# A graph-network layer on one core: layer 2 of the second node tile in turned form, and GpSimd's elementwise work moved beside VectorE's statistics

## The diff under test

Tile r = 2 gets the turned layer 2 as well: `hid_hi`, `hid_lo` and `xt` exist per tile, ScalarE casts two more halves, VectorE subtracts two more, TensorE issues six fp32r matmuls of 512 columns where it issued eight float32 ones of 128 columns (the records show each of these as two). The result and its store take the same form as for r = 1, and the second `xt` tile is loaded from DRAM for every pair. GpSimd's `xb` addition is gone. In a joint step GpSimd first waits until VectorE has ended the step before (`agg_lo_set`), then makes `ea_lo`, sets the row numbers and issues the gathers; before, the order was row numbers, gathers, `ea_lo`, `xb`, with no such wait. ScalarE casts `ea_hi` at the start of the step.

```diff
 # GpSimd
             def joint_step(e, j):
+                pool.wait_ge(agg_lo_set, tile_no(2, j) + 1)
+                if e + 1 < EG:
+                    low_ea(e + 1)
                 set_dst(e)
                 if e + 2 < EG:
                     gather(e + 2)
-                if e + 1 < EG:
-                    low_ea(e + 1)
-                if j + 1 < NJ:
-                    keep_x(2, j + 1, True)
 # TensorE
-                layer2_turned(j, turn + 1)
+                layer2_turned(1, j, turn + 1)
                 if j + 1 < NJ:
                     turn_nodes(2, j + 1)
                     sum_window(2, j + 1)
-                layer2(2, turn + 2)
+                layer2_turned(2, j, turn + 2)
 # ScalarE
             def joint_step(e, j):
                 turn = edge_turn(e, True)
                 more = j + 1 < NJ
+                if e + 1 < EG:
+                    high_ea(e + 1, True)
                 if more:
                     normalise(1, j + 1, True)
...
-                hidden_turned(j, turn + 1, 0)
-                if e + 1 < EG:
-                    high_ea(e + 1, True)
-                hidden_turned(j, turn + 1, 1)
-                high_hidden(j, turn + 1, 0, before_node(1, j, True))
-                hidden(2, turn + 2, 0, before_node(2, j, True))
-                high_hidden(j, turn + 1, 1, before_node(1, j, True))
-                hidden(2, turn + 2, 1, before_node(2, j, True))
+                hidden_turned(1, j, turn + 1, 0)
+                hidden_turned(1, j, turn + 1, 1)
+                high_hidden(1, j, turn + 1, 0, before_node(1, j, True))
+                hidden_turned(2, j, turn + 2, 0)
+                high_hidden(1, j, turn + 1, 1, before_node(1, j, True))
+                hidden_turned(2, j, turn + 2, 1)
+                high_hidden(2, j, turn + 2, 0, before_node(2, j, True))
                 if more:
                     high_nodes(1, j + 1, True)
                 if e + 1 < EG:
                     high_edges(e + 1)
+                high_hidden(2, j, turn + 2, 1, before_node(2, j, True))
                 edge_highs(e, True)
 # VectorE
                 if more:
                     mark(1, j + 1)
-                low_hidden(j)
+                low_hidden(1, j)
                 if more:
                     low_nodes(1, j + 1)
                 if e + 1 < EG:
                     low_edges(e + 1)
                 edge_results(e, True)
                 if more:
                     mark(2, j + 1)
+                low_hidden(2, j)
                 edge_rests(e)
                 node_results(1, j, True)
...
-                if r == 1:
-                    dve.wait_ge(xt_loaded[j % 2], 16 * (j // 2 + 1))
...
-                    return
-                dve.wait_ge(xb_set[r], j + 1)
-                nc.vector.tensor_tensor(res[r][:, :, :], tiled(l2_ps[turn % 2]), xb[r][j % 2][:, :, :], ALU.add).then_inc(results, 1)
+                dve.wait_ge(xt_loaded[r][j % 2], 16 * (j // 2 + 1))
+                nc.vector.scalar_tensor_tensor(out=res[r][:, :], in0=l2_ps[turn % 2][:, :], scalar=b2_turned[:, 0:1],
+                                               in1=xt[r][j % 2][:, :], op0=ALU.add, op1=ALU.add).then_inc(results, 1)
 # SyncE
-                load_xt(j + 1, True)
+                for r in (1, 2):
+                    load_xt(r, j + 1, True)
```

More of the change, by code:

```diff
@@ L32, in gnn_program @@
     EPS = 1e-5
-    LOADS = 16 * (3 + C)
+    LOADS = [16 * (3 + C), 16 * (2 + C)]
     FIRST = 3
@@ L40, in gnn_program @@
     ST = 4 * T
-    LIMIT = G * (FIRST - 1) - G // 2 + P
+    LIMIT = G * (FIRST - 2) + P
     assert RUN * P == EP and NT * G == NP_ROWS and NT == 2 * NJ and NJ == EG and FIRST % 2 == 1
@@ L61, in gnn_program @@
         b1 = [sb("b1e", [P, C]), sb("b1n", [P, C])]
-        b2 = [sb("b2e", [P, D]), sb("b2n", [P, D])]
+        b2 = sb("b2e", [P, D])
         w2hi = sb("w2n_hi", [P, C, D], F32R)
@@ L66, in gnn_program @@
         b2_turned = sb("b2_turned", [P, 1])
-        hid_hi = sb("hid_hi", [P, C, G], F32R)
-        hid_lo = sb("hid_lo", [P, C, G], F32R)
-        xt = [sb(f"xt{b}", [P, G]) for b in range(2)]
+        hid_hi = [None] + [sb(f"hid_hi{r}", [P, C, G], F32R) for r in (1, 2)]
+        hid_lo = [None] + [sb(f"hid_lo{r}", [P, C, G], F32R) for r in (1, 2)]
+        xt = [None] + [[sb(f"xt{r}{b}", [P, G]) for b in range(2)] for r in (1, 2)]
         ident = sb("ident", [P, P])
@@ L125, in gnn_program @@
         xin = [None] + [[sb(f"xin{r}{b}", [P, T, D]) for b in range(3)] for r in (1, 2)]
-        xb = [None] + [[sb(f"xb{r}{b}", [P, T, D]) for b in range(2)] for r in (1, 2)]
         win = [None] + [sb(f"win{r}", [P, T, ROW]) for r in (1, 2)]
         hot = [None] + [sb(f"hot{r}", [P, T, P], BF16) for r in (1, 2)]
-        res = [None] + [sb(f"res{r}", [P, T, D]) for r in (1, 2)]
+        res = [None] + [sb(f"res{r}", [P, G]) for r in (1, 2)]
         edge_ps = [ps(f"edge_ps{s}", [P, G]) for s in range(2)]
@@ L185, in gnn_program @@
         hid_set = sem("hid_set")
-        hid_hi_set = sem("hid_hi_set")
-        hid_lo_set = sem("hid_lo_set")
+        hid_hi_set = [None] + [sem(f"hid_hi_set{r}") for r in (1, 2)]
+        hid_lo_set = [None] + [sem(f"hid_lo_set{r}") for r in (1, 2)]
         w2hi_set = sem("w2hi_set")
@@ L190, in gnn_program @@
         b2_loaded = sem("b2_loaded")
-        xt_loaded = [sem(f"xt_loaded{b}") for b in range(2)]
+        xt_loaded = [None] + [[sem(f"xt_loaded{r}{b}") for b in range(2)] for r in (1, 2)]
         l2_done = sem("l2_done")
@@ L283, in load_weights @@
                 sp.dma_start(w2[n][:, :, :], weight2.rearrange("(c p) n -> p c n", p=P)).then_inc(loaded[n], 16)
-                sp.dma_start(b2[n][:, :], bias2.unsqueeze(0).to_broadcast([P, D])).then_inc(loaded[n], 16)
+                if n == 0:
+                    sp.dma_start(b2[:, :], bias2.unsqueeze(0).to_broadcast([P, D])).then_inc(loaded[n], 16)
             def load_ea(e):
@@ L292, in load_x, with load_xt @@
                 wait(sp, normed[r], (j - 2) * T)
-                if r == 2:
-                    wait(sp, xb_set[r], j - 2)
                 sp.dma_start(xin[r][j % 3][:, :, :], tile_of(x_tiles, tile_no(r, j))).then_inc(x_loaded[r][j % 3], 16)
-            def load_xt(j, fast):
+            def load_xt(r, j, fast):
                 if j > 1:
-                    sp.wait_ge(results, node_turn(1, j - 2, fast) + 1)
-                sp.dma_start(xt[j % 2][:, :], x_turned[j * P:(j + 1) * P, :]).then_inc(xt_loaded[j % 2], 16)
+                    sp.wait_ge(results, node_turn(r, j - 2, fast) + 1)
+                t = tile_no(r, j)
+                sp.dma_start(xt[r][j % 2][:, :], x_turned[t * P:(t + 1) * P, :]).then_inc(xt_loaded[r][j % 2], 16)
             def store_rel(e, fast):
@@ L335, in store @@
                 sp.wait_ge(results, node_turn(r, j, fast) + 1)
-                sp.dma_start(tile_of(out, tile_no(r, j)), res[r][:, :, :]).then_inc(stored[r], 16)
+                t = tile_no(r, j)
+                sp.dma_start(out[t * P:(t + 1) * P, :], res[r][:, :]).then_inc(stored[r], 16)
             sp.dma_start(src_all[:, :], src_cols).then_inc(idx_loaded, 16)
@@ L352, in _ @@
             sp.dma_start(b2_turned[:, :], ea_b2.unsqueeze(1)).then_inc(b2_loaded, 16)
-            load_xt(0, True)
+            for r in (1, 2):
+                load_xt(r, 0, True)
             def edge_step(e, last, fast):
@@ L388, in pair_step @@
                     store(2, j - 1, fast)
-                if j + 1 < NJ:
-                    load_xt(j + 1, fast)
+                for r in (1, 2):
+                    if j + 1 < NJ:
+                        load_xt(r, j + 1, fast)
                 for r in (1, 2):
@@ L420, in set_dst @@
                 nc.gpsimd.tensor_copy(rel_row[b][:, :, AT], dst_f[:, e * T:(e + 1) * T]).then_inc(dst_set, 1)
[L422 to L427, removed]
             def low_ea(e):
@@ L463, in edge_step @@
                     gather(e + 2)
-                if last:
-                    pool.wait_ge(loaded[1], LOADS)
-                    keep_x(2, 0, fast)
                 if FIRST < e + 1 < EG:
@@ L559, in layer1, with layer2, layer2_turned @@
                 last.then_inc(l1_done, 1)
-            def layer2(r, turn):
+            def layer2(turn):
                 pe.wait_ge(hid_set, C * (turn + 1))
                 wait(pe, results, turn - 1)
-                w = w2[min(r, 1)]
                 for k in range(T):
                     for c in range(C):
-                        last = nc.tensor.matmul(l2_ps[turn % 2][:, k * P:(k + 1) * P], hid[r][:, c, k * P:(k + 1) * P],
-                                                w[:, c, :], start=(c == 0), stop=(c == C - 1))
+                        last = nc.tensor.matmul(l2_ps[turn % 2][:, k * P:(k + 1) * P], hid[0][:, c, k * P:(k + 1) * P],
+                                                w2[0][:, c, :], start=(c == 0), stop=(c == C - 1))
                 last.then_inc(l2_done, 1)
-            def layer2_turned(j, turn):
```

(77 more changed lines are left out.)

19 lines of the change are left out of this document (8 added, 11 removed).

## What the kernel has to compute

```python
h = relu(layernorm(x))                                  # per node, eps 1e-5
rel = relu([h[src], h[dst], edge_attr] @ re_w1 + re_b1) @ re_w2 + re_b2
agg = segment_sum(rel, dst, num_segments=50000)
upd = relu([h, agg] @ ea_w1 + ea_b1) @ ea_w2 + ea_b2
return x + upd
```

## The kernel as it stood

| | before |
|---|---|
| time, median of 3 runs | 937.26 us (936.28 to 939.46) |
| profiled execution | span 935.1 us |
| busy share of the span | TensorE 96%, VectorE 93%, ScalarE 69%, GpSimd 64% |
| 400 to 500 us | TensorE 99.42 us, VectorE 97.34 us, ScalarE 72.47 us, GpSimd 67.73 us; granted clock 1.00, DMA share 0.64 |
| the chain that ended last | TensorE 73%, VectorE 19%, ScalarE 3% |
| result of r = 1 / of r = 2 on VectorE | 744 / 691 ns, mean of 22 each (400 to 800 us) |
| `hid_hi` cast on ScalarE | 0.62 us, two per step |
| `xb` on GpSimd | mean 2346 ns, 49 times |
| `ea_lo` on GpSimd | mean 1320 ns, 45 times |
| one gather on GpSimd | means 994 and 1016 ns, 392 in all, about 1.27 us from start to start |

### One profiled run, no edit

The page is one execution under the profiler, slowest core; times in us unless marked ns, Lnnn a source line. Parts: engine busy times, 40 slices in busy tenths (PEclk is TensorE's granted clock), DMA queues, the critical chain, the costliest instruction groups (busy, mean ns, idle before and its releaser), DMA issues.

```text
span 935.1 us, 20272 instructions
## 1 busy us (share of the span) xinstructions
PE 900.8 (96%) x5960; PEld 777.1 (83%) x5960; DVE 868.6 (93%) x2255; ACT 646.0 (69%) x1278; POOL 595.3 (64%) x551
## 2 busy tenths in 40 slices
PE   4879999999999999999999999999999999999987
PEld 3658888888888888888888888888888888888876
DVE  6889999999999999999999999999999999999763
ACT  1357777767767777776776777777677677777754
POOL 7785776776677677676666757767766776772210
PEclk8979999999999999999999999999999999999999
DMA  7254666666576566666657656665665665665442
GB/s 215 73 145 135 189 191 184 168 206 183 168 212 185 166 195 194 181 177 196 181 166 210 186 166 183 195 188 172 199 184 169 202 193 166 191 196 160 139 147 88
DMA packets 121302, 164.67 MB, mean 176 GB/s; under 512 B 18912, under 2 KB 71008, under 8 KB 121184
## 3 DMA queue, kind: packets, MB, share of 16 engines
q1 hardware_dynamic: 108640, 137.58, 48.4%
q0 software_dynamic: 12544, 25.72, 10.7%
HBM read 117.76 MB, written 45.46 MB: 175 GB/s over the span
## 4 chain that ended last, share of the span: by engine, by line
PE 73%; DVE 19%; ACT 3%; SPq 2%; issue 2%; DMA 1%; DVEq 0%; ACTq 0%
PE l_ps L552 26%; PE l_ps L567 14%; PE l_ps L557 13%; PE agg_ps L517 6%; PE edge_ps L500 4%; DVE h L846 4%; PE node_ps L508 3%; DVE st L805 2%; PE l_ps L576 2%; PE l_ps L577 2%; PE l_ps L580 2%; DVE lo L853 2%; DVE st L810 2%; DVE hid_lo L877 1%; DVE rel_row L886 1%
## 5 line engine op out<-in xcount | busy, mean ns | idle before, releaser
L410 POOL DMA_INDIRECT gath<-in_x,dst_all x196 | 194.8, 994 | 59.7 <-issue 59.7
L410 POOL DMA_INDIRECT gath<-in_x,src_all x196 | 199.2, 1016 | 52.7 <-issue 51.2
L708 ACT ACTIVATE h<-xin,shift,rs 128x128 f32<-128x128 f32 x392 | 165.1, 485 | 0.0
L433 POOL TENSOR_TENSOR ea_lo<-ea_in,ea_hi 128x512 fp32r<-128x512 f32 x45 | 59.4, 1320 | 163.3 <-ACT ea_hi L663 163.3
L846 DVE TENSOR_SCALAR h<-gath,rs,shift 128x128 f32<-128x128 f32 x392 | 155.2, 470 | 2.0 <-DVE shift L837 0.3
L552 PE MATMUL l_ps<-hi,w1n_hi 128*128 128x512 f32 x392 | 155.3, 396 | 0.8 <-ACT hid L694 0.8
L552 PE MATMUL l_ps<-hi,w1n_lo 128*128 128x512 f32 x392 | 154.8, 395 | 0.0
L426 POOL TENSOR_TENSOR xb<-xin,b2n 128x512 f32<-128x512 f32 x49 | 115.0, 2346 | 36.9 <-DVE res L900 36.9
L557 PE MATMUL l_ps<-lo,w1n_hi 128*128 128x512 f32 x392 | 123.2, 395 | 0.0
L877 DVE TENSOR_TENSOR hid_lo<-hid,hid_hi 128x512 fp32r<-128x512 f32 x98 | 100.8, 1060 | 9.3 <-ACT hid_hi L700 9.3
L689 ACT ACTIVATE hid<-l_ps,b1e 128x512 f32<-128x512 f32 x98 | 66.7, 681 | 57.3 <-PE l_ps L557 57.3
(11 more groups left out here) (110 smaller groups left out, 1966.2 us busy)
## 6 DMA issues: line engine op xcount, KB each, us to landing
win<-rel_rows SPq DMA_DIRECT2D x392, 98.0 KB, 2.1
xin<-in_x_tiles SPq DMA_DIRECT2D x98, 256.0 KB
out<-res SPq DMA_DIRECT2D x98, 256.0 KB, 3.4
rel_rows<-rel_row SPq DMA_DIRECT2D x49, 392.0 KB, 2.5
ea_in<-in_ea_t SPq DMA_DIRECT2D x49, 256.0 KB, 3.2
xt<-in_x_turned SPq DMA_DIRECT2D x49, 256.0 KB, 4.6
gath<-in_x,src_all POOLq DMA_INDIRECT x196, 2.6
gath<-in_x,dst_all POOLq DMA_INDIRECT x196, 2.7
```

The source lines that it names most:

```text
L410: nc.gpsimd.indirect_dma_start(gath[b][:, s, k, :], None, x, bass.IndirectOffsetOnAxis(ap=idx[:, e * T + k:e * T + k + 1], axis=0)).then_i ...
L433: nc.gpsimd.tensor_tensor(ea_lo[e % 2][:, :], ea_in[e % 2][:, :], ea_hi[e % 2][:, :].bitcast(F32), ALU.subtract).then_inc(ea_lo_set, 1)
L708: last = nc.scalar.activation(h[r][:, k, :], xin[r][j % 3][:, k, :], ACT.Identity, bias=shift[j % 2][:, b:b + 1], scale=rs[j % 2][:, b:b + 1])
```

## Measured

Change in run time: +6.0%.

The changed kernel takes 994.5 us (993.4 to 995.0) against 936.8 us, a ratio of 1.0605, 95% interval 1.0585 to 1.0625. It is 58 us slower; 13 us less were forecast.

The account below looks back on a forecast made before the run. TensorE's instruction stream was taken to bound the step, with VectorE just behind. 937.3 - 13.7 (layer 2 swap) + 1 (last pair) gave 924.5, and 924 us with a smoother TensorE order; range 917 to 936.

Parts of the forecast that it names:

- the step is TensorE's instruction stream: Long joint stage: TensorE, busy 99.4 of 100 us, sets the step of about 17.9 us; VectorE about 0.5 us behind.
- the swap of layer 2: TensorE, second tile: turned form 1.48 us instead of 1.76, saving 0.28 us in each of 49 steps, 13.7 us in all.
- VectorE changes by +1.41 and about -1.9 us per step: VectorE: added subtractions and result cost 1.41 us; fewer GpSimd collisions return most of 1.9 us; net minus 0.5 us per step.
- ScalarE gets two casts and has 27% idle: ScalarE: two added casts of 0.62 us, set against 27% idle time; no cost entered in the sum.
- The strongest way to a slower kernel: GpSimd's 1.3 us subtraction holds up VectorE's statistics, gathers come late; step grows some 0.4 us, about 955 us; slower 0.09.
- the turned chain of the last pair: End of the kernel: the last pair's chain in turned form is longer by about 1 us.

## Looking back

### Why the prediction was wrong

The main cause: the two subtractions added to VectorE, and to a smaller part a cast added to ScalarE, lie on a loop through VectorE, ScalarE and TensorE that had almost no slack, while all that the change saves lies outside it. The loop runs from VectorE's row of low parts up to the end of the statistics (`spread`), through ScalarE's square root and the hidden cast behind it, through TensorE's layer 1 of the node tiles and the transposes, to ScalarE's high part and back to VectorE's low part. The step grew from 17.95 to 19.12 us, in nearly all of 46 joint steps. Leaving out the two subtractions gave 49 of the 58 us back (945.4 us). Moving one small instruction of ScalarE, the square root, behind the two hidden casts that stood behind it gave 55 of them back with all of the work still done (939.4 us, step 17.69 us).

Point by point:

- That the step is TensorE's instruction stream, with VectorE about 0.5 us per step behind it, was true of the kernel before: in its joint steps TensorE had four waits, of 0.4 us at most.
- That the swap of layer 2 takes 0.28 us out of each step, all of it on the path: the size was right. The turned form took 1.49 us against 1.76, and with the loop out of the way the median step fell by 0.26 us. That it lies on the path was wrong for the changed kernel, where layer 2 is not in the loop and TensorE waited 1.16 us in each step.
- That VectorE changes by +1.41 and about -1.9 us per step and so stays behind TensorE: here the prediction failed. Both terms were nearly right as sums. The added work was about 1.25 us (2 x 0.60 from start to start, and 0.05 for the new result); `hid_lo` fell from 1051 to 690 ns and `h` from 488 to 359 ns, 1.75 us per step for two and eight of them; and VectorE's total does fit. But a sum over an engine does not tell where in the step the terms stand. The added subtractions stand in VectorE's unbroken row between the low part of the node features and `spread`; from one to the other it was 10.7 us before (510.30 to 503.05 plus one step) and 11.7 us after (500.46 to 512.20). The relief stands after `spread`, in `h` and in `hid_lo` of the first tile, where VectorE then waits for ScalarE: 1.20 us ahead of the next low part. The gain became idle time, the cost went into the loop.
- What closed the loop was an order on ScalarE that no total shows: the square root, which waits for `spread`, stands ahead of a hidden cast whose input was ready some 1.8 us earlier, and TensorE waits for that cast. The order was the same in the kernel before, but there the cast had ended about 0.3 us before TensorE needed it (504.15 against 504.41 in one step). With the square root moved by one place the loop closed through the next cast and the time was still 968.6 us; only behind that one, too, did it open. That step of the kernel before:

```profile
503.05 0.18 DVE L829 TENSOR_TENSOR spread<-square,total 128x16 f32<-128x16 f32 x1
503.27 0.31 ACT L657 ACTIVATE sd<-spread,eps 128x16 f32<-128x16 f32 x1 [0.70 <-DVE spread L829]
503.48 0.67 ACT L689 ACTIVATE hid<-l_ps,b1e 128x512 f32<-128x512 f32 x1
504.41 0.39 PE L552 MATMUL l_ps<-hi,w1n_hi 128*128 128x512 f32 x1
510.30 0.68 DVE L859 SCALAR_TENSOR_TENSOR lo<-node_ps,hi 128x512 fp32r<-128x512 f32 x1
```

- That ScalarE gets two casts and has 27% idle is harmless as a sum; but one of them stands ahead of the high part that VectorE waits for, at 518.43. Moving it past that high part alone gave 7.5 us (987.0 us).
- The strongest way to a slower kernel was said to be that GpSimd holds up the statistics and the gathers come late, 955 us. Neither happened. The statistics took 278 ns beside `ea_lo`, VectorE waited for no gather, and with GpSimd's order put back the kernel took 997.3 us. The Trainium skill, "SBUF — State Buffer", section "Who interferes with whom", has it that a VectorE instruction with at most one SBUF input, outside the two-port modes, does not contend with GpSimd, while one with two SBUF inputs does against a GpSimd instruction that reads SBUF. The traces agree on both: 278 ns for the statistics, 288 at most, and up to 1770 ns, with a median of 679, for `hid_lo` in the kernel before, beside GpSimd's elementwise work.
- That the turned chain of the last pair costs about 1 us was too little for the end. The stretch from the last reciprocal on grew by 5.0 us (38.8 to 43.8). TensorE's waits in it add up to 10.0 us, against 5.1 before: 6.1 against 4.1 for the window marks, which stand behind the added subtractions of the second tile, 2.2 against 0.8 for a hidden cast behind the square root, and 1.2 that is new for a high part. For some 3 us of it TensorE ran at the lower of its two clocks, 1.2 GHz (granted 0.50 from 975 to 977 us, after 2.48 us idle). With the loop opened the end is as long, and that is one reason why that kernel is level with the one before and not faster: 0.26 us x 46 = 12 us would be there to save, 4.9 us were in hand at the last reciprocal but one, and 5.3 us went in the stretch behind it. What each of these would give back was not measured by a run of its own.

The Trainium skill, "Perfetto Trace Analysis", section "Optimization Strategy", advises to find the gaps on the engine that is being optimised and the semaphore that ends each one. That reading, of the waits of the kernel after (TensorE for ScalarE's hidden cast, 51.8 us), led straight to the loop. The trace of the kernel before had next to no gap on TensorE; what had to be looked at there was the slack of 0.3 us.

### What to carry to other kernels

When engines work in a ring, with each one's step waiting for another's, add the cost to the ring and not to the engine: follow the chain from an instruction to the same one a step later, through every semaphore and every in-order neighbour, and see whether the added work stands on it and the saved work does too. An engine with 27% idle time can close such a ring by order alone, if an instruction that waits for a late result stands ahead of one that others wait for. After taking such an instruction off the ring, look for the next place at which it closes; here one place further gave back 26 of the 58 us, and behind the next cast too it was 55.

### What the runs showed of the hardware

With GpSimd's half of the change on the kernel before, a VectorE instruction of 16 elements per partition (`shift`, two inputs in SBUF) took 1.27 us beside a GpSimd addition of 512 elements per partition, against 0.17 us without it. It ended with the GpSimd instruction (511.08 + 1.27 against 511.03 + 1.29), so here the collision cost the length of the GpSimd instruction and not that of the small one.

TensorE's granted clock fell to 0.50 (1.2 GHz) for about 3 us behind idle times of 2.25, 2.48 and 2.48 us in the kernel with the loop opened and behind one of 2.48 us in the changed one. It stayed at 1.00 (2.4 GHz) behind idle times of 2.23 and 2.99 us in the changed kernel and of 2.22 us in the kernel before. So here the length of the idle time just before did not tell by itself whether the clock would fall.

A gather's time from issue to landing rose from a median of 2.7 us to 5.2 us with the change (400 to 800 us), at a DMA share that did not rise from 400 to 600 us (0.63 before, 0.61 after), and was 3.8 us with GpSimd's old order. In the changed kernel no engine waited for it, and why it rose was not settled.
